# Second attention layer: scores of two quarters of the heads issued together, in turn from the lower and the upper 64 rows, one pair ahead

**Profiler page.** The page is one execution under the profiler, slowest core; times in us unless marked ns, Lnnn a source line. Parts: engine busy times, 40 slices in busy tenths (PEclk is TensorE's granted clock), DMA queues, the critical chain, the costliest instruction groups (busy, mean ns, idle before and its releaser), DMA issues. The chain is left out here.

```text
span 835.2 us, 16100 instructions
## 1 busy us (share of the span) xinstructions
PE 698.5 (84%) x5159; PEld 537.6 (64%) x5159; DVE 558.2 (67%) x1129; ACT 506.1 (61%) x1146; POOL 328.1 (39%) x308
## 2 busy tenths in 40 slices
PE   4366757659999999996897999999999878799990
PEld 2244545437877788884785878787787755566660
DVE  7689899985688898867765666757667434233332
ACT  3677687627887788873455776666566623244440
POOL 3545565672203232203122434365374512532322
PEclk9767695857999999997999999899899999899995
DMA  4685444311799993204000112020120011111105
GB/s 120 153 210 127 88 88 101 60 23 41 181 164 169 172 156 88 51 1 138 1 1 5 47 43 84 6 86 30 46 63 11 20 33 29 60 42 38 40 25 151
DMA packets 121734, 62.43 MB, mean 75 GB/s; under 512 B 66098, under 2 KB 110005, under 8 KB 121536
## 3 DMA queue, kind: packets, MB, share of 16 engines
q1 hardware_dynamic: 98112, 46.37, 24.0%
q10 hardware_dynamic: 21280, 10.95, 9.4%
q0 software_dynamic: 2272, 4.24, 1.5%
HBM read 41.11 MB, written 19.83 MB: 73 GB/s over the span
## 5 line engine op out<-in xcount | busy, mean ns | idle before, releaser
L1020 DVE TENSOR_TENSOR b_in_lo<-b_inner,b_in_hi 128x512 fp32r<-128x512 f32 x128 | 101.8, 830 | 38.1 <-ACT b_in_hi L956 37.8
L968 ACT ACTIVATE b_inner<-b_up,b_b_now 128x512 f32<-128x512 f32 x128 | 87.4, 686 | 32.8 <-PE b_up L721 31.4
L1683 POOL TENSOR_TENSOR f_prob<-f_expd,f_rtotal 128x512 f32<-128x512 f32 x64 | 66.6, 1040 | 103.4 <-DVE f_rtotal L1890 99.9
L1822 ACT ACTIVATE f_expd<-f_s,f_negmax 128x128 f32<-128x128 f32 x256 | 90.4, 372 | 13.4 <-DVE f_negmax L1882 12.8
L600 POOL TENSOR_TENSOR a_prob<-a_expd,a_rtotal 128x1024 f32<-128x1024 f32 x32 | 75.6, 2364 | 55.2 <-DVE a_rtotal L514 55.2
L1877 DVE COPY_PREDICATED_SCALAR f_s<-f_mask,f_fill 128x512 f32 x64 | 48.0, 750 | 58.5 <-issue 58.4
L1722 PE MATMUL f_s<-qk 64*128 64x128 f32 x512 | 76.2, 292 | 5.4 <-ACT f_expd L1822 5.0
L956 ACT ACTIVATE b_in_hi<-b_inner 128x512 fp32r<-128x512 f32 x128 | 79.8, 632 | 0.0
L2178 DVE TENSOR_TENSOR d_inner<-d_relu,d_u 128x512 f32<-128x512 f32 x39 | 26.8, 687 | 70.5 <-PE d_u L2072 68.1
L1722 PEld LDWEIGHTS f_s<-qk 64*128 64x128 f32 x512 | 63.8, 194 | 15.6 <-ACT f_expd L1822 8.0
L2044 POOL DMA_INDIRECT expert_rows<-d_y,d_rows x39 | 38.0, 974 | 83.6 <-DVE d_y L2185 82.1
(11 more groups left out here) (276 smaller groups left out, 1729.9 us busy)
## 6 DMA issues: line engine op xcount, KB each, us to landing
routed_rows<-b_empty ACTq DMA_DIRECT2D x1, 8385.0 KB, 92.3
b_gate_rows<-gate_rows SPq DMA_DIRECT2D x8, 1024.0 KB, 15.0
kn<-k_parts SPq DMA_DIRECT2D x16, 288.0 KB
qn<-q_parts SPq DMA_DIRECT2D x16, 288.0 KB
b_w<-in_W_dram SPq DMA_DIRECT2D x14, 256.0 KB, 17.7
d_rows<-routed_rows SPq DMA_DIRECT2D x39, 65.0 KB, 1.8
qk<-in_Wg_dram SPq DMA_DIRECT2D x8, 256.0 KB, 2.9
qk<-in_Wu_dram SPq DMA_DIRECT2D x8, 256.0 KB, 3.1
```

Source lines behind the costliest of these rows:

```text
L968: a.activation(inner[:, k % 2, c, :], up_ps[:, c, :], ACT.Gelu, bias=b1_now[:, b, c:c + 1]).then_inc(innered, 1)
L1020: v.tensor_tensor(in_lo[:, k % 2, c, :], inner[:, k % 2, c, :], in_hi[:, k % 2, c, :].bitcast(F32), ALU.subtract).then_inc(in_lo_done, 1)
L1683: g.tensor_tensor(prob[:, q % 2, :, :], expd[:, q, :, :], rtotal[:, q, :].unsqueeze(2).broadcast_to([P, HQ, T]), ALU.mult).then_inc(probed, 1)
L1822: ins = a.activation(expd[:, q, j, :], s_ps[:, q % 2, j, :], ACT.Exp, bias=negmax[:, q, j:j + 1], accum_out=total[:, q, j:j + 1])
```

**Old kernel.**

| | us |
|---|---|
| median of three runs | 839.25 |
| lowest, highest | 838.6, 841.72 |
| the profiled execution | 836.98 |
| its span | 835.2 |
| TensorE busy in the span | 698.5 |
| weight loads (beside TensorE) | 537.6 |
| VectorE, ScalarE, GpSimd busy | 558.2, 506.1, 328.1 |

**Reference program.**

```python
q = (Q @ wQ_w.T + wQ_b).reshape(N, -1, H, DK).transpose(0, 2, 1, 3)
k = (K @ wK_w.T + wK_b).reshape(N, -1, H, DK).transpose(0, 2, 1, 3)
v = (V @ wV_w.T + wV_b).reshape(N, -1, H, DV).transpose(0, 2, 1, 3)
scores = jnp.einsum('bhqd,bhkd->bhqk', q, k) * scale
scores = jnp.where(attnMask[:, None, :, :], jnp.float32(-10000.0), scores)
attns = jax.nn.softmax(scores, axis=-1)
out = jnp.einsum('bhqk,bhkd->bhqd', attns, v)
out = out.transpose(0, 2, 1, 3).reshape(N, -1, DV * H)
return out @ wOut_w.T + wOut_b
```

**Change tried.** Scores get four PSUM banks, one for each quarter; the turned probabilities and the mixed outputs go from two banks to one each. The scores of two quarters, one on the lower and one on the upper 64 partitions, are issued together, head by head in turn between the halves, in the odd slot before the first of the two; the first pair is issued ahead of the first values. Waits follow: a pair waits for the exponentials of the pair that used its banks before, a turn for the copy of the turn before it, a mix for the copy of the mix before it.

```diff
--- before.py
+++ after.py
@@ -1635,9 +1635,9 @@
         expd, prob = sb("f_expd", [P, NQ, HQ, T]), sb("f_prob", [P, 2, HQ, T])
         probT = sb("f_probT", [P, NQ, HQ, T])
         outT = sb("f_outT", [P, 2, NC // 2, T])
-        s_ps = ctx.enter_context(nc.psum_tensor("f_s", [P, 2, HQ, T], F32))
-        t_ps = ctx.enter_context(nc.psum_tensor("f_t", [P, 2, HQ, T], F32))
-        o_ps = ctx.enter_context(nc.psum_tensor("f_o", [P, 2, NC // 2, T], F32))
+        s_ps = ctx.enter_context(nc.psum_tensor("f_s", [P, NQ, HQ, T], F32))
+        t_ps = ctx.enter_context(nc.psum_tensor("f_t", [P, HQ, T], F32))
+        o_ps = ctx.enter_context(nc.psum_tensor("f_o", [P, NC // 2, T], F32))
         v_ps = ctx.enter_context(nc.psum_tensor("f_v", [P, GT], F32))
         y_ps = ctx.enter_context(nc.psum_tensor("f_y", [P, GT], F32))
         route.place_xnT(nc, ctx, "f", GB)
@@ -1713,35 +1713,37 @@
                     three_passes(t, v_ps[:], cq_hi[:, b, :], cq_lo[:, b, :], wv_hi[:, cols], wv_lo[:, cols],
                                  True, True).then_inc(val_mm, 1)
 
-                def scores(n, q):
-                    s = slot(n, q)
-                    if s >= 2:
-                        t.wait_ge(exped, s - 1)
+                def scores(pair):
+                    n, p = pair // 2, pair % 2
+                    if pair >= 2:
+                        t.wait_ge(exped, 2 * pair - 2)
                     for j in range(HQ):
-                        m, rows = head(q, j) // 2, slice(q % 2 * DK, q % 2 * DK + DK)
-                        ins = t.matmul(s_ps[:, q % 2, j, :], qk[rows, 0, n, m, :], qk[rows, 1, n, m, :],
-                                       start=True, stop=True)
-                    ins.then_inc(scored, 1)
+                        for side in range(2):
+                            q = 2 * p + side
+                            m, rows = head(q, j) // 2, slice(side * DK, side * DK + DK)
+                            ins = t.matmul(s_ps[:, q, j, :], qk[rows, 0, n, m, :], qk[rows, 1, n, m, :],
+                                           start=True, stop=True)
+                    ins.then_inc(scored, 2)
 
                 def turn(n, q):
                     s = slot(n, q)
                     t.wait_ge(probed, s + 1)
-                    if s >= 2:
-                        t.wait_ge(probTed, s - 1)
+                    if s:
+                        t.wait_ge(probTed, s)
                     for j in range(HQ):
-                        ins = t.transpose(t_ps[:, q % 2, j, :], prob[:, q % 2, j, :], ident[:])
+                        ins = t.transpose(t_ps[:, j, :], prob[:, q % 2, j, :], ident[:])
                     ins.then_inc(turned, 1)
 
                 def mix(n, half):
                     t.wait_ge(probTed, n * NQ + (2 * half + 2))
                     if half == 0:
                         t.wait_ge(valued, 2 * n + 2)
-                    if n:
-                        t.wait_ge(outTed, 2 * n + half - 1)
+                    if n or half:
+                        t.wait_ge(outTed, 2 * n + half)
                     for j in range(HQ):
                         for side in range(2):
                             h = head(2 * half + side, j)
-                            ins = t.matmul(o_ps[side * DK:side * DK + DK, half, j, :],
+                            ins = t.matmul(o_ps[side * DK:side * DK + DK, j, :],
                                            val[:, n % 2, h * DK:h * DK + DK], probT[:, 2 * half + side, j, :],
                                            start=True, stop=True)
                     ins.then_inc(mixed, 1)
@@ -1776,11 +1778,13 @@
                     if at == 11:
                         t.wait_ge(route.pos_done, k + 1)
 
+                scores(0)
                 values(0, 0)
                 values(0, 1)
                 for n in range(NB):
                     for q in range(NQ):
-                        scores(n, q)
+                        if q % 2 == 1 and slot(n, q) + 1 < SLOTS:
+                            scores((slot(n, q) + 1) // 2)
                         if q >= 2 and n + 1 < NB:
                             for k, at in routing(slot(n, q)):
                                 if at == 6:
@@ -1819,7 +1823,7 @@
                     if n:
                         a.wait_ge(probed, s - NQ + 1)
                     for j in range(HQ):
-                        ins = a.activation(expd[:, q, j, :], s_ps[:, q % 2, j, :], ACT.Exp,
+                        ins = a.activation(expd[:, q, j, :], s_ps[:, q, j, :], ACT.Exp,
                                            bias=negmax[:, q, j:j + 1], accum_out=total[:, q, j:j + 1])
                     ins.then_inc(exped, 1)
 
@@ -1827,13 +1831,13 @@
                     a.wait_ge(turned, slot(n, q) + 1)
                     if n:
                         a.wait_ge(mixed, 2 * n + (q // 2 - 1))
-                    a.activation(probT[:, q, :, :], t_ps[:, q % 2, :, :], ACT.Copy).then_inc(probTed, 1)
+                    a.activation(probT[:, q, :, :], t_ps[:], ACT.Copy).then_inc(probTed, 1)
 
                 def copy_out(n, half):
                     a.wait_ge(mixed, 2 * n + half + 1)
                     if n:
                         a.wait_ge(yed, n)
-                    a.activation(outT[:, half, :, :], o_ps[:, half, :, :], ACT.Copy).then_inc(outTed, 1)
+                    a.activation(outT[:, half, :, :], o_ps[:], ACT.Copy).then_inc(outTed, 1)
 
                 def route_step(k, at):
                     if at == 4:
@@ -1874,12 +1878,12 @@
                     if q == 0:
                         batch.wait_loaded(v, n)
                     v.memset(tick[:], 0.0)
-                    v.copy_predicated(s_ps[:, q % 2, :, :], mask[:, n % 2, :].unsqueeze(1).broadcast_to([P, HQ, T]),
+                    v.copy_predicated(s_ps[:, q, :, :], mask[:, n % 2, :].unsqueeze(1).broadcast_to([P, HQ, T]),
                                       fill[:].unsqueeze(2).broadcast_to([P, HQ, T])).then_inc(masked, 1)
                     v.wait_ge(masked, s + 1)
                     if n:
                         v.wait_ge(exped, s - NQ + 1)
-                    v.tensor_reduce(negmax[:, q, :], s_ps[:, q % 2, :, :], AX.X, ALU.max,
+                    v.tensor_reduce(negmax[:, q, :], s_ps[:, q, :, :], AX.X, ALU.max,
                                     negate=True).then_inc(maxed, 1)
 
                 def invert(n, q):
```

**Forecast.** The prediction took TensorE to bound the second attention: 32 pairs save 35 us, a third is lost to the probabilities' loop, about 24 us stays, 839 - 24 = 815 us, range 804 to 830.

**Effect.** Change in run time: -3.7%.

| | before | after |
|---|---|---|
| median, us | 838.92 (4 runs, 833.59 to 841.72) | 807.65 (4 runs, 807.05 to 807.82) |
| ratio, 95% interval | | 0.9634, 0.9593 to 0.9675 |
| profiled execution, us | 836.98 | 807.56 |
| its span, us | 835.2 | 805.8 |
| TensorE busy in the span | 698.5 | 655.0 |

The account below looks back on a forecast made before the run.

Parts of the forecast that it names:

- Two halves of the array run side by side.: TensorE, second attention's scores: a pair's sixteen records, issued in turn, take about 1.2 us, saving 1.1 us a pair.
- the slower way: Scores' weight loads serve one row half at a time; pair keeps 2.3 us, turn and copy wait: 845 us; slower: 0.05.
- All of it in a stage whose limit is TensorE.: Second attention: TensorE, busy 29.54 of 30 us, is the limit, so 32 pairs save 35 us there.
- A third is lost to the loop.: Turn, copy, exponentials, probabilities, turn two slots later: 5 us for two slots; TensorE waits, about 24 us of gain stays.
- The single banks add little.: PSUM banks for turns and outputs: one each adds little, since copies finish before the next turn has its probabilities.

**Why the prediction was right, and where its reasons were not.**

**The direction and the size.** Forecast were 815 us with a range of 804 to 830, by a saving of 35 us of TensorE time on the scores, a third of which would be lost. Measured were 807.65 us, ratio 0.9634.

**The main cause.** The gain has two parts that overlap. One is that records on the lower and the upper 64 rows, issued in turn, run side by side: sixteen take 1.16 us where eight on one half took 1.16, and the scores' share of TensorE's time in the stage (the second attention) fell from 76.2 to 38.4 us. The other is the lead: the scores are there before VectorE asks for them. Halves in turn without the lead took 816.27 us beside 841.56 of the kernel before (2.8% less); the lead alone, one slot ahead, every quarter by itself, into four banks, took 820.98 (2.3% less); both together give 3.7%. So neither part is the cause alone: each recovers much of the same time, and added to the other it brings 0.9 (the lead) or 1.4 points (the halves, with the lead's depth going from one slot to a pair). With banks and lead kept and only the order changed, all lower records of a pair first and then all upper, a pair took 1.71 us and the kernel 813.8: the turn-taking itself is worth some 0.5 points (uncertain, since the intervals of the two ratios overlap), and the halves overlap in part even in that order.

**"Two halves of the array run side by side."** Right. It rested on the mix, whose sixteen records alternate between halves of the columns, and on one start of the stage where the second half's records overlapped the first's. The estimate for a pair was 1.2 us; the trace shows 1.16, and the slower way that the prediction named, in which weight loads serve one half at a time and a pair keeps 2.3 us, did not come. The Trainium skill's page "TensorEngine Tiling (Array Packing)" says under Key Properties that different tiles can execute weight loads and matmuls in parallel, and the trace agrees: the weight loads of the scores cover 32.2 us after and 63.8 before, with the same 512 loads of some 0.19 us.

**"All of it in a stage whose limit is TensorE."** This is the step that failed: the prediction took TensorE for the only limit and priced nothing but its work. It was read from one full stretch, 29.54 of 30 us, and the whole stage had 212.24 of 228.0. The lead alone (with four score banks) removed none of TensorE's work (75.85 us of scores for 76.2) and still made the kernel 2.3% faster, with TensorE's idle time in the stage down from 15.8 to 6.5 us: the stage before was held in turn by TensorE and by the way from scores through maximum, exponentials and product back to TensorE. VectorE's 58.4 us of standing still for the scores told of that way, and the prediction gave the lead no price. Halving GpSimd's product (two of a quarter's four heads left out), which takes nothing from TensorE, points the same way: the kernel before became 1.0% faster with it (0.5 to 1.5%), though the profile shows only 2.5 us of that in the stage.

**"A third is lost to the loop."** Right in kind; that the size fits is partly luck. TensorE's busy time fell by 41.6 us and its idle time grew by 14.1 (a third of 41.6 is 13.9). But the turns' wait for the probabilities, the loss that the prediction meant, grew by 22.7 - 3.6 = 19.1, nearly half; the end of the scores' wait for the exponentials, 5.0 us, which it had not priced, made up for the rest. That this wait bounds the changed kernel is shown by halving the product there: 795.13 us for 807.65, with TensorE's busy time unchanged. A round of the loop in the changed kernel (timeline, other instructions left out):

```profile
509.00 0.66 PE L1734 MATMUL f_t<-ident,f_prob 128*128 128x128 f32 x4
...
509.69 0.60 ACT L1834 ACTIVATE f_probT<-f_t 128x512 f32<-128x512 f32 x1 [0.41 <-PE f_t L1734]
...
510.02 1.09 PE L1746 MATMUL f_o<-f_probT,f_val 128*64 128x128 f32 x16
...
511.16 0.60 ACT L1840 ACTIVATE f_outT<-f_o 128x512 f32<-128x512 f32 x1 [0.87 <-PE f_o L1746]
...
512.13 0.37 ACT L1826 ACTIVATE f_expd<-f_s,f_negmax 128x128 f32<-128x128 f32 x1
...
513.93 1.04 POOL L1683 TENSOR_TENSOR f_prob<-f_expd,f_rtotal 128x512 f32<-128x512 f32 x1 [1.98 <-DVE f_rtotal L1894]
...
515.03 0.66 PE L1734 MATMUL f_t<-ident,f_prob 128*128 128x128 f32 x4 [0.64 <-POOL f_prob L1683]
```

From one turn to the next but one it is 6.03 us, where the estimate was 5: the prediction left out that ScalarE, in its fixed order, first waits 0.87 us for the mix and copies its output before it comes to the exponentials (here also one copy for the routing, of 0.6 us). GpSimd then stands still for 1.98 us and TensorE for 0.64. Without a step of the routing on TensorE and ScalarE the estimate was nearer: between these two turns, four slots apart, lie 10.78 us, 5.39 for two slots, with one stop of 1.06 us:

```profile
492.25 0.66 PE L1734 MATMUL f_t<-ident,f_prob 128*128 128x128 f32 x4 [1.06 <-POOL f_prob L1683]
...
503.03 0.66 PE L1734 MATMUL f_t<-ident,f_prob 128*128 128x128 f32 x4 [1.06 <-POOL f_prob L1683]
```

The whole stage took 200.5 / 32 = 6.3 us for two slots; the routing steps, the stage's two ends and the clock make up the difference, in shares that were not measured.

**"The single banks add little."** Right: alone, in the kernel before, they gave 841.02 us beside 841.56. In the changed kernel, whose eight banks are all taken, double banks were not tried; there turns and mixes waited 1.5 us in all for ScalarE's copies of the turns. The Trainium skill's page "TensorEngine Tiling (Array Packing)" warns under PSUM Bottleneck that tiling speeds up TensorE but not the evacuation of PSUM. The trace does not show that limit here: ScalarE, which empties the banks of turns and outputs, is busy for 149.04 of 200.5 us. Its copies count as steps of the loop.

**Where the excess over the forecast came from.** The forecast took 24 us off 839; the medians moved by 31, the stage in the two profiles by 27.5. TensorE's saved time was larger than the 35 us (41.6, of which the scores are 37.8). The other 3.8 us are of instructions that did not change; the granted clock of the stage was 0.95 before and 0.97 after, so by an estimate (the share not granted, times the length) 11.4 us of full speed were missing before and 6.0 after. Of the almost 4 us between the stage's 27.5 and the medians' 31, some 2 lie outside the stage in the profiles, and the profiled execution of the kernel before was 1.9 us below its median. Why is not shown; the runs of the kernel before lie 8 us apart.

**What to carry to other kernels.**

When an engine is busy for 93% of a stage, look at what the other engines wait for before calling it the limit: an engine that stands still at one point of every round (here VectorE, 58.4 us, for scores that could have been issued earlier) is the sign of a loop, and issuing its input a step ahead may pay nearly as much as halving the time of the busy engine's costliest step (here 2.3% and 2.8%). Matmuls that contract over 64 rows were worth issuing in turn from both halves (here into different banks; one bank was not tried), and after that the loop through the other engines held the stage more than the array did. Price such a change with the loop's time for two slots written out in the order in which each engine really works, waits for other tiles included.

**What the runs showed of the hardware that was not expected.**

Two halves of the rows overlap even when they are not issued in turn: eight lower records followed by eight upper took 1.71 us, 0.6 us less than twice 1.16, and not only at the start of a stage: 32 such pairs took 56.06 us of TensorE's time, 1.75 each.

In the kernel before the clock fell behind a short stop of TensorE. Timeline of TensorE, then three stretches of 8 us with busy time and granted clock:

```profile
596.40 0.60 PE L1552 MATMUL f_y<-w_first 128*128 128x32 f32 x2 [1.23 <-DVE w_first L1498]
...
597.36 2.07 PE L1722 MATMUL f_s<-qk 64*128 64x128 f32 x8
```

```profile
588.00:596.00 8.00, 7.00 (x62) 5.89 (x60) 6.46 (x30) 5.59 (x24) 2.95 (x4) 1.00 0.38 110
596.00:604.00 8.00, 7.60 (x40) 6.45 (x41) 6.22 (x19) 2.59 (x10) 2.46 (x3) 0.57 0.00 1
604.00:612.00 8.00, 7.92 (x68) 6.79 (x67) 5.21 (x18) 5.69 (x27) 4.26 (x6) 1.00 0.44 127
```

TensorE stood still for 1.23 us, waiting for a routing step of VectorE, and the stretch from 596 us on had a granted clock of 0.57, mostly the lower level of 1.2 GHz: eight records of scores took 2.07 us for 1.16. A stop alone does not decide it: in the changed kernel TensorE stood still for 1.39 us before 540.42 us, longer than that, and the granted clock of the stretches around it stayed at 1.00:

```profile
540.42 0.66 PE L1734 MATMUL f_t<-ident,f_prob 128*128 128x128 f32 x4 [1.39 <-POOL f_prob L1683]
```

```profile
535.40:539.40 4.00, 3.63 (x41) 2.73 (x39) 1.94 (x5) 3.41 (x14) 3.60 (x6) 1.00 0.50 166
539.40:543.40 4.00, 2.98 (x37) 2.52 (x38) 2.90 (x7) 2.92 (x14) 3.64 (x4) 1.00 0.16 42
543.40:547.40 4.00, 4.00 (x41) 3.65 (x42) 2.92 (x10) 3.33 (x15) 2.97 (x4) 1.00 0.84 242
```

What does decide it is not shown.
